# Two layers of graph attention and spectral diffusion on one core: another order of VectorE's opening, and two tables from VectorE to ScalarE

**Trace summary.** The page is one execution under the profiler, slowest core; times in us unless marked ns, Lnnn a source line. Parts: engine busy times, 40 slices in busy tenths (PEclk is TensorE's granted clock), DMA queues, the critical chain, the costliest instruction groups (busy, mean ns, idle before and its releaser), DMA issues.

```text
span 1922.9 us, 45945 instructions
## 1 busy us (share of the span) xinstructions
PE 1877.3 (98%) x16843; PEld 1663.7 (87%) x16843; DVE 1307.5 (68%) x2706; ACT 783.1 (41%) x912; POOL 121.7 (6%) x206
## 2 busy tenths in 40 slices
PE   7589999999999999999999999999999999999999
PEld 4478888888888888888888888888888888888888
DVE  4999999999999999999983332122233555555553
ACT  0777767767777766776750100000001111111111
POOL 0001111111111111111110000000000000000000
PEclk9799999999999999999999999999999999999999
DMA  8589999999999999999985001400000211111111
GB/s 313 218 317 323 333 341 328 338 335 331 330 333 342 336 329 340 329 331 342 329 287 188 1 1 48 153 2 1 1 1 14 61 56 57 57 57 57 57 53 32
DMA packets 127272, 370.41 MB, mean 193 GB/s; under 512 B 12240, under 2 KB 65680, under 8 KB 94448
## 3 DMA queue, kind: packets, MB, share of 16 engines
q1 hardware_dynamic: 126928, 369.31, 54.6%
q0 software_dynamic: 160, 0.20, 0.1%
q10 hardware_dynamic: 128, 0.07, 0.0%
HBM read 327.49 MB, written 41.94 MB: 192 GB/s over the span
## 4 chain that ended last, share of the span: by engine, by line
PE 93%; DVE 1%; ACT 0%; DMA 0%; issue 0%; DVEq 0%; ACTq 0%; SPq 0%
PE bank L991 45%; PE bank L1041 23%; PE bank L1030 23%; PE bank L977 1%; ACT misc L419 0%; DMA aq_d<-misc 0%; DVE misc L626 0%; DVE misc L661 0%; DVE misc L644 0%; DVE misc L656 0%; DVE misc L649 0%; DVE misc L634 0%; DVE parts L676 0%; DVE x L916 0%; DVE misc L662 0%
## 5 line engine op out<-in xcount | busy, mean ns | idle before, releaser
L991 PE MATMUL bank<-z_region,misc 128*128 128x258 f16 x8192 | 915.4, 274 | 6.4 <-DVE misc L661 6.3
L991 PEld LDWEIGHTS bank<-z_region,misc 128*128 128x128 fp8e4 x8192 | 803.2, 98 | 107.8 <-issue 7.6
L419 ACT ACTIVATE misc<-stage_region 128x2048 uint8<-128x2048 f32 x252 | 474.1, 1905 | 109.5 <-DVE misc L649 85.4
L1041 PE MATMUL bank<-stage_region,f_region 128*128 128x256 f16 x4096 | 447.4, 273 | 0.0
L1030 PE MATMUL bank<-y_region,f_region 128*128 128x256 f16 x4096 | 447.3, 273 | 0.0
L1041 PEld LDWEIGHTS bank<-stage_region,f_region 128*128 128x128 fp8e4 x4096 | 400.7, 98 | 46.5
L1030 PEld LDWEIGHTS bank<-y_region,f_region 128*128 128x128 fp8e4 x4096 | 400.8, 98 | 46.4
L626 DVE TENSOR_SCALAR misc<-f_region,nf 128x4096 uint8<-128x4096 f32 x128 | 300.8, 2350 | 5.0 <-DMA f_region<-f_region 4.9
L661 DVE TENSOR_SCALAR misc<-misc 128x512 uint32<-128x512 uint32 x448 | 172.5, 421 | 19.2 <-issue 12.7
L544 ACT ACTIVATE sd<-mv,eps 128x1 f32<-128x1 f32 x64 | 18.8, 294 | 380.3 <-DVE mv L910 380.3
L527 ACT ACTIVATE misc<-bank 128x256 f32<-128x256 f32 x32 | 9.7, 390 | 386.5 <-PE bank L1030 386.5
(11 more groups left out here) (92 smaller groups left out, 907.5 us busy)
## 6 DMA issues: line engine op xcount, KB each, us to landing
stage_region<-in_adj SPq DMA_DIRECT2D x256, 1024.0 KB, 7.5
aq_d<-misc SPq DMA_DIRECT2D x64, 256.0 KB, 3.8
lt_d<-misc SPq DMA_DIRECT2D x64, 256.0 KB, 7.8
z_region<-aq_d SPq DMA_DIRECT2D x16, 1024.0 KB, 8.0
misc<-lt_d SPq DMA_DIRECT2D x64, 256.0 KB, 2.6
z_region<-in_in2T SPq DMA_DIRECT2D x8, 1024.0 KB, 15.9
y_region<-in_x SPq DMA_DIRECT2D x4, 1024.0 KB, 17.5
xt<-in_x SPq DMA_DIRECT2D x64, 64.0 KB, 3.2
```

Source lines behind the costliest of these rows:

```text
L419: act.activation(a[:, SLOT[k], :], stage[:, k, :], ACT.Copy, scale=float(3 << 2 * k)).then_inc(a_ready, 1)
L991: last = pe.matmul(acc(par, m), m_8[:, m, k % 2, i // HL, :, i % HL], z[:, t, m, 0:Z], start=(t == 0), stop=(t == T - 1))
L1041: last = pe.matmul(bank[4 + s][:, 0:2 * C], slab[:, r, t // HL, :, t % HL], z2[:, t, :], start=(t == 0), stop=(t == T - 1))
```

**Old kernel.**

| what | us |
|---|---|
| median of 3 runs (1922.8 to 1924.43) | 1924.38 |
| the profiled execution's own time | 1924.66 |
| its span in the trace | 1922.9 |
| TensorE (PE) matmuls busy | 1877.3 |
| VectorE (DVE) busy | 1307.5 |
| ScalarE (ACT) busy | 783.1 |

**Task.**

```python
f1 = in_fts @ w2 + b2;  f2 = in_fts @ w3 + b3          # in_fts = inlayer2 @ W1.T
logits = adj * (f1[:, None] + f2[None, :])
coefs = softmax(leaky_relu(logits, 0.01) - 1e9 * (adj == 0), axis=1)
x = layernorm(x + coefs @ x)
x_spec = adj.T @ (x * mass[:, None])
x = layernorm(x + adj @ (diffusion_coefs * x_spec))     # diffusion_coefs: exp of outer sums
```

**Change tried.** Three things change in the opening, none in the loops. On VectorE the wait for `f2_mended` moves into the first compare, and the tables of tiles 0 with their low parts, the unrounded table (1, 0) and the sums stand in front of that compare. The tables (2, 1) and (6, 1) go from VectorE's `table` to ScalarE's `table_by_tile`. The masks (0, 1) stand later, the masks (1, 1) stand ahead of the second compare of block 2 instead of at the head of block 1's `row_block`. The order of the other steps on both engines is shifted with them.

```diff
 # ScalarE
+            split_high(0, 0)
+            split_high(0, 1)
             edge_bytes_first(0)
-            split_high(0, 0)
+            table_by_tile(1, 1)
+            split_high(1, 0)
             edge_bytes_first(2)
-            split_high(0, 1)
-            split_high(1, 0)
-            table_by_tile(1, 1)
             split_high(1, 1)
             edge_bytes_first(1)
             split_high(2, 0)
             edge_bytes_first(3)
+            table_by_tile(2, 1)
             split_high(2, 1)
...
             split_high(6, 0)
+            table_by_tile(6, 1)
+            split_high(6, 1)
             edge_bytes(1, 3)
-            split_high(6, 1)
 # VectorE
             def compare(r, j, fresh=False):
-                if not (fresh and j == 0):
+                if fresh:
+                    dve.wait_ge(f2_mended, 16)
+                else:
                     dve.wait_ge(c_step, CS * r + 2 * j)
...
-                masks(ib, 1, par)
+                if not first:
+                    masks(ib, 1, par)
...
-            dve.wait_ge(f2_mended, 16)
-            compare(0, 0, True)
             dve.wait_ge(act_prep, 3)
             dve.tensor_scalar(wj[:, :, :], wj[:, :, :], ZS * LO, None, ALU.mult).then_inc(dve_prep, 1)
             dve.wait_ge(dve_prep, 8)
             table(0, 0)
             table(0, 1)
             table_low(0, 0)
-            merge_c(0, 0, True)
+            table_low(0, 1)
             table(1, 0)
             sums_and_factors()
-            table_low(0, 1)
+            compare(0, 0, True)
             table_low(1, 0)
-            compare(0, 1)
+            merge_c(0, 0, True)
             table(2, 0)
-            merge_c(0, 1)
             table_low(1, 1)
             merge_a(0, 0)
+            compare(0, 1)
             table_low(2, 0)
-            table(2, 1)
+            merge_a(0, 1)
             table(3, 0)
-            merge_a(0, 1)
...
             compare(2, 0)
+            masks(1, 0, 1)
             merge_c(2, 0)
+            masks(1, 1, 1)
             merge_a(2, 0)
             compare(2, 1)
-            row_block(1, 1, 0)
+            row_block(1, 1, 0, True)
```

More of the change, by code:

```diff
@@ L483, in _ @@
             edge_bytes_first(3)
+            table_by_tile(2, 1)
             split_high(2, 1)
             split_high(3, 0)
+            edge_bytes(1, 0)
             table_by_tile(3, 1)
             split_high(3, 1)
-            edge_bytes(1, 0)
             split_high(4, 0)
+            edge_bytes(1, 2)
             bank_out(0, 0, True)
-            edge_bytes(1, 2)
             split_high(4, 1)
+            edge_bytes(1, 1)
             split_high(5, 0)
-            edge_bytes(1, 1)
             table_by_tile(5, 1)
@@ L502, in _ @@
             split_high(7, 1)
+            edge_bytes(2, 0)
             bank_out(1, 1, True)
-            edge_bytes(2, 0)
             edge_bytes(2, 2)
@@ L779, in _ @@
             table_low(0, 0)
-            merge_c(0, 0, True)
+            table_low(0, 1)
             table(1, 0)
             sums_and_factors()
-            table_low(0, 1)
+            compare(0, 0, True)
             table_low(1, 0)
-            compare(0, 1)
+            merge_c(0, 0, True)
             table(2, 0)
-            merge_c(0, 1)
             table_low(1, 1)
             merge_a(0, 0)
+            compare(0, 1)
             table_low(2, 0)
-            table(2, 1)
+            merge_a(0, 1)
             table(3, 0)
-            merge_a(0, 1)
+            merge_all_a(0)
             table_low(2, 1)
-            merge_all_a(0)
+            merge_c(0, 1)
             table_low(3, 0)
             merge_all_c(0)
+            table(4, 0)
             compare(1, 0)
-            table(4, 0)
+            table_low(3, 1)
             label(0, True)
-            table_low(3, 1)
+            table(4, 1)
             table_low(4, 0)
-            table(4, 1)
+            masks(0, 0, 0, True)
             table(5, 0)
-            masks(0, 0, 0, True)
             merge_c(1, 0)
-            masks(0, 1, 0, True)
             table_low(4, 1)
             table_low(5, 0)
+            merge_a(1, 0)
+            table(6, 0)
+            masks(0, 1, 0, True)
+            table_low(5, 1)
+            table_low(6, 0)
+            dve.wait_ge(mean_summed, 1)
+            dve.tensor_copy(xmean, bank[2][:, 0:C]).then_inc(mean_ready, 1)
             compare(1, 1)
-            table(6, 0)
-            table_low(5, 1)
-            merge_c(1, 1)
             masks(0, 2, 0)
-            merge_a(1, 0)
-            table_low(6, 0)
-            table(6, 1)
             table(7, 0)
             table_low(6, 1)
+            merge_c(1, 1)
             merge_a(1, 1)
@@ L822, in _ @@
             merge_all_a(1)
-            dve.wait_ge(mean_summed, 1)
-            dve.tensor_copy(xmean, bank[2][:, 0:C]).then_inc(mean_ready, 1)
+            table_low(7, 0)
+            label(1)
             masks(0, 3, 0)
-            label(1)
-            table_low(7, 0)
             table_low(7, 1)
+            compare(2, 0)
             masks(1, 0, 1)
-            compare(2, 0)
             merge_c(2, 0)
+            masks(1, 1, 1)
             merge_a(2, 0)
             compare(2, 1)
-            row_block(1, 1, 0)
+            row_block(1, 1, 0, True)
             with dve.Fori(1, T // 2 - 1) as q:
```

**Outcome.** New time over old: 0.996, so close to no change.

The changed kernel takes 1916.74 us (median of 6 runs, 1916.01 to 1917.56) against 1924.41 us before (6 runs beside them): 7.67 us less, ratio 0.996 with a 95% interval of 0.9947 to 0.9973, which lies below 1. The forecast was 1918.5 us. The span in the trace falls from 1922.9 to 1915.1 us.

The account below looks back on a forecast made before the run. Behind the opening TensorE bounds the kernel; until then it waits for VectorE, up to the label of block 2. Gain 4.7 + 2.4 - 1.2 = 5.9 us, so 1924.4 - 5.9 = 1918.5 us, range 1915.5 to 1921.8.

Parts of the forecast that it names:

- What bounds the opening: Opening: TensorE waits for VectorE until 160 us; the label of row block 2 sets the end, its wait 0.51 us.
- The filled wait: VectorE before its first compare: some 4.7 us of the 4.95 us wait for the mended row filled with tables and low parts.
- The two tables: Two of twelve tables leave VectorE, saving 2.36 us (2.4 in the sum); ScalarE takes them at 2.45 us each.
- The walk through the new order: Opening steps with known durations: first transposes near 73.5 instead of 76.82 us, label of block 2 near 109 instead of 114.64.
- almost without a pause: VectorE from 47.80 us to the label of block 2: claimed to work with almost no waits.
- The term for new waits: VectorE waiting for ScalarE: 0.6 us before table 1's low part, 0.6 us before the first adjacency merge; 1.2 us back.
- only small gaps behind the label: TensorE behind the label of block 2: only small gaps follow, and from 160 us on no idle time.
- The masks (1, 1): Block 1's second mask, ahead of the next compare: closes the gap in front of it, gains nothing beyond.
- The rival that wasn't: Opening: ScalarE becomes the limit, its 4.9 us more land whole on block 2's label; 1929.3 us, slower given 0.07.

**Why the prediction was nearly right, and 1.8 us short.**

The forecast was 1918.5 us, a gain of 5.9 us; measured were 1916.74 us, a gain of 7.67 us. The main cause of the gain is that about 8 us left VectorE's row of work between 43 us and the label of row block 2: this row, the steps that VectorE runs one after the other, takes 63.72 instead of 71.78 us, 8.06 us less. (The label is the step that joins the bits of a row block for TensorE's transposes.) Behind it TensorE runs on with little idle time.

What bounds the opening. The prediction said that not the first products but the label of block 2 sets the end. With the first products alone put 4.92 us later the kernel took 1916.86 us, the same as 1916.74, so the first products don't set the end. That the label does holds only to within about 1 us. In that kernel the label came 0.6 us later, in one with the masks (1, 1) put back behind the second compare of block 2 0.7 us later, and neither took longer (1916.86 and 1916.23 us). By the chain of waits it is not the label itself: the chain leaves VectorE a few steps ahead of it, at the last merge of block 2's adjacency bytes, and runs on through the store of these bytes (6.70 us before, 6.43 us after). The merge and the label stand in one row, and both moved by 8.31 us; no run took them apart.

The filled wait. The prediction said that some 4.7 us of the 4.95 us that VectorE waits for the mended row can be filled with tables that don't need it (the row of f2 that a DMA brings for the compares). With the first compare set ahead of the tables again, and ScalarE's first adjacency bytes ahead of its first two high parts, the wait was back at 4.80 us, some 1.2 us more of waits for ScalarE and TensorE came with it, and the kernel took 1921.98 us, 5.24 us more. In that trace VectorE stood idle for these 4.80 us although the tables, which started at 42.91 us where they came first, stood behind the compare. The Trainium skill (Perfetto Trace Analysis, Per-engine timelines, under Tensor Engine Instruction) says of the execution queues of VectorE and ScalarE that they are strict FIFO; the trace agrees with 4.80 us of wait in front of ready work.

The two tables. The prediction put the two column tables that left VectorE for ScalarE at 2.4 us; with both back on VectorE the kernel took 1918.77 us, 2.03 us more. ScalarE paid 2.43 and 2.45 us for them, each twice VectorE's price, and could: it was busy 18.64 and 18.98 of 20 us in its two fullest windows, and VectorE waited only 0.64 us for it up to the label. The Trainium skill (VectorE: DVE Perf Modes, the section on the TRN2 errata) gives a ScalarE step from SBUF to SBUF 224 cycles plus one for each element; for 128 elements at its 1.2 GHz that makes an estimate of 293 ns, 2.35 us for eight. The trace agrees with it for the row of eight, 2.43 us or 304 ns each; the record of one step is longer, 386 ns in the median, and overlaps the next.

Which step was off. The walk through the new order put the label of block 2 near 109 us; it came at 106.33 us. The prediction took VectorE to work almost without a pause up to that label, and so its sum lacked a term: in the kernel before, VectorE waits 1.64 us for ScalarE's adjacency bytes ahead of the merge of block 2, on the way to that label, and in the changed kernel it does not wait there. With the masks (1, 1) alone put back behind the second compare of block 2, 0.52 us of this wait returned. For the rest the traces only suggest a cause: ScalarE's first bytes of block 2 are begun ahead of `bank_out`, its copy of the transposes, instead of behind it; no run took this apart. The term for new waits was mis-sized as well, 0.64 us instead of 1.2, and the filled wait counted whole, 4.95 us instead of 4.7. With these set right the sum is 4.95 + 2.3 + 1.64 - 0.64 = 8.25 us at the label, 2.35 us more than the 5.9 us of the forecast.

What came back. The prediction expected only small gaps behind the label and had no term for them. TensorE's lead over the kernel before is 8.31 us at the transposes for block 2 and 7.70 us at those for block 8; until 181.72 us the chain of waits runs through the stores of the merged adjacency bytes, 5.00 to 6.43 us a store. This is known of one traced execution only: in the traces of four kernels that differ from this one by one edit each, the chain passes one store. So the forecast came within 1.8 us partly by luck, as what it lacked up to the label and what it lacked behind it have opposite signs.

The masks (1, 1). The prediction gave their new place no gain, and it has none: without it the kernel took 1916.23 us, 0.51 us less, with ranges of runs that overlap. In that trace TensorE runs through from 122.62 us although the label is 0.70 us later; by the chain, the store issued 0.70 us later landed at about the same time (ScalarE's step behind it began at 111.00 us instead of 111.16). No run took the store away, so the cause stays open.

The rival that wasn't. The prediction's strongest way to a slower kernel was ScalarE as the limit of the opening, at 1929.3 us. It fell with the two tables put back on VectorE: with less work for ScalarE the kernel took 2.03 us more.

**What to carry to other kernels.**

In an opening in which one engine works without a pause towards the step that the bound engine waits for, add up that engine's row: waits filled, work handed off, and every wait of before that the new order also removes, for the last is easily forgotten. A wait early in the row, as here in front of the first compare, can be filled if anything behind it has its operands. Once that row is shorter, look at what else the next blocks wait for: here a store, on the chain once before and five times in the trace after.

**What the hardware showed that was not expected.**

The store of 256 KB of merged bytes took 5.00 to 6.43 us from issue to the next step in five blocks of the changed kernel; the one on the chain of the kernel before took 6.70 us, so it did not become slower. In the window of 100 to 120 us the DMA engines were busy 0.99 of the time and moved 375 GB/s, against 0.76 and 281 GB/s in the same window before. That is not a higher rate: the same work stands 8.3 us later in the kernel before, and there, from 108.3 to 128.3 us, the share is 0.99 too, at 372 GB/s.

The granted clock of TensorE in the window of 80 to 100 us (1.00 is 2.4 GHz, lower figures are means with stretches at 1.2 GHz) went from 0.84 to 1.00 as its products began earlier, and was 0.89 with the products put 4.92 us later; with 0.89 and with 1.00 the kernel ended alike (1916.86 and 1916.74 us).
